# Three hops of slot 6 moved into the tail of layer 0, and batch 1's stacks sent ahead of the bulk loads

## The diff under test

FULL, PT and SEM of slot 6 no longer run in slot 4 but in the tail behind slot 3, after the text products of heads 16, 18 and 19, all in bank 5. SEMT of slot 6 stays in slot 4. DVE's rest of Q of slot 6, which stood behind the tail's second head, stands behind the first. On SP, batch 1's keys are stored and stacked before ctxT and xT of batch 2, batch 1's queries and the text of batch 1 follow, then batch 2's keys, and only then the loads for batch 3 and the constants.

```diff
+TAIL = {16: ("FULL", 6), 18: ("PT", 6), 19: ("SEM", 6)}
...
         for kind in ("FULL", "PT", "SEM", "SEMT"):
-            keys[kind] = [(kind, next2)]
+            if (kind, next2) not in TAIL.values():
+                keys[kind] = [(kind, next2)]
...
+            if s == B - 1:
+                for h in sorted(TAIL):
+                    self.hop[TAIL[h]] = (n, 5, used[5])
+                    used[5] += 1
                     n += 1
...
             first_to_stack()
-            for b in range(2, B):
+            keys_to_stack(1)
+            load_ctx(sp, 2)
+            load_x(sp, 2)
+            queries_to_stack(1)
+            load_text(1)
+            keys_to_stack(2)
+            for b in range(3, B):
                 load_ctx(sp, b)
                 load_x(sp, b)
             load(bo[:], "bo", loaded_late)
             load(ipmask[:], "ipmask", loaded_late)
             load(wvip[:], "wvip", loaded_w[0])
             load(wo[:], "wo", loaded_wo)
-            keys_to_stack(1)
-            queries_to_stack(1)
+            queries_to_stack(2)
             sp.dma_start(wq[:, 1:NL], t["wq"][:, 1:NL]).then_inc(loaded_wq[1], 16)
             load_later(0)
-            load_text(1)
-            keys_to_stack(2)
-            queries_to_stack(2)
             maxima_to_stack(1, 0)
...
# TensorE; ScalarE the same behind its square_norm
                     for h in quad_heads(QUADS - 1):
                         text_product(s, h)
+                        if h in TAIL:
+                            hop(TAIL[h])
...
# VectorE
                         copy_text(s, h)
-                        if h == H - 4:
+                        if h == H - 5:
                             for key in parts_at(B * H):
                                 hop(key)
+                        if h in TAIL and TAIL[h][0] == "FULL":
+                            hop(TAIL[h])
+                        if h - 1 in TAIL and TAIL[h - 1][0] == "FULL":
+                            full_stage(TAIL[h - 1], 1)
+                            full_stage(TAIL[h - 1], 2)
```

More of the change, by code:

```diff
@@ L369, in __init__ @@
                     used[bank] += 1
+                    n += 1
+            if s == B - 1:
+                for h in sorted(TAIL):
+                    self.hop[TAIL[h]] = (n, 5, used[5])
+                    used[5] += 1
                     n += 1
```

## The program it belongs to

```python
q = hidden_states @ Wq
k_text = text @ Wk
scores = jnp.einsum('bhqd,bhkd->bhqk', q_h, ip_k_h) * scale
text_probs = jax.nn.softmax(jnp.einsum('bqc,bkc->bqk', q, k_text) * scale, axis=-1)
q_sem = jnp.einsum('bqk,bkc->bqc', text_probs, text)
sem = jnp.einsum('bqc,bnc->bqn', q_sem, ip) * scale
fused = scores + SEM_SCALE * sem[:, None, :, :]
ip_probs = jax.nn.softmax(fused, axis=-1)
```

## The kernel as it stood

| | before |
|---|---|
| median of 3 runs | 626.79 us (624.75 to 627.04) |
| the profiled execution's own time | 623.39 us |
| its span in the trace | 621.6 us |
| PE busy | 553.0 us (89%) |
| DVE / ACT busy | 391.8 us (63%) / 397.2 us (64%) |
| POOL busy | 152.9 us (25%) |
| mean granted PE clock | 0.964 |

### Its profile

How to read it: one execution, slowest core, us unless ns; L and a number is a source line. 1 busy time by engine, 2 the same in 40 slices (tenths; PEclk the granted TensorE clock), 3 DMA queues, 4 the chain that set the end, 5 groups by cost and what they waited for, 6 DMA issues and landing times.

```text
span 621.6 us, 12418 instructions
## 1 busy us (share of the span) xinstructions
PE 553.0 (89%) x4140; PEld 364.8 (59%) x4140; DVE 391.8 (63%) x1585; ACT 397.2 (64%) x1003; POOL 152.9 (25%) x257
## 2 busy tenths in 40 slices
PE   8899989999999999997778868879898899888886
PEld 4667656676777777773444535446555565554544
DVE  4534557665455455437766998987767868778123
ACT  3875646655676568557755778876657766656762
POOL 5213012000200020014344576651311211112111
PEclk9998999999999999996886999899989999999999
DMA  7866244500450040005022141432432524210100
GB/s 201 189 157 176 61 87 102 129 4 21 141 128 8 17 111 7 8 17 116 8 67 62 35 102 56 88 98 67 111 78 71 131 51 111 69 28 12 27 2 21
DMA packets 61260, 46.31 MB, mean 74 GB/s; under 512 B 4482, under 2 KB 59722, under 8 KB 61198
## 3 DMA queue, kind: packets, MB, share of 16 engines
q1 hardware_dynamic: 60334, 44.81, 29.8%
q10 hardware_dynamic: 864, 0.71, 0.5%
HBM read 27.95 MB, written 17.55 MB: 73 GB/s over the span
## 4 chain that ended last, share of the span: by engine, by line
PE 61%; DVE 21%; ACT 10%; issue 5%; POOL 2%; DMA 1%; SPq 0%; DVEq 0%; ACTq 0%
PE bank L958 21%; DVE negmax L1491 8%; PE bank L966 8%; PE bank L871 5%; PE bank L927 5%; PE bank L987 4%; PE bank L1022 4%; ACT probs L1210 4%; PE bank L839 4%; DVE bank L1518 3%; DVE bank L1506 2%; PE bank L934 2%; DVE rest L1632 2%; PE bank L856 1%; PE bank L1058 1%
## 5 line engine op out<-in xcount | busy, mean ns | idle before, releaser
L1491 DVE TENSOR_REDUCE negmax<-bank 128x2 f32<-128x154 f32 (+3 forms) x600 | 187.5, 366 | 19.3 <-PE bank L839 18.7
L1210 ACT ACTIVATE probs<-bank 128x512 f32<-128x512 f32 x260 | 142.9, 595 | 46.8 <-PE bank L871 28.0
L958 PE MATMUL bank<-early_late,probs 128*128 128x269 f32 x640 | 167.7, 405 | 1.9 <-DVE parts_out L1529 1.7
L958 PEld LDWEIGHTS bank<-early_late,probs 128*128 128x128 f32 x640 | 115.9, 191 | 37.5 <-issue 11.0
L1257 ACT ACTIVATE bank<-bank 128x256 f32<-128x256 f32 x160 | 59.6, 373 | 60.9 <-PE bank L958 60.0
L871 PE MATMUL bank<-qstack,kstack 54*128 54x256 bf16 (+1 forms) x600 | 60.8, 280 | 34.2 <-ACT probs L1210 12.9
L871 PEld LDWEIGHTS bank<-qstack,kstack 54*128 54x128 bf16 (+1 forms) x600 | 18.9, 94 | 82.8 <-ACT probs L1210 46.1
L839 PE MATMUL bank<-kstack,qstack 48*128 48x256 bf16 x624 | 64.9, 278 | 2.0 <-issue 1.5
L1835 POOL TENSOR_TENSOR shared<-shared 128x512 f32<-128x512 f32 x40 | 51.4, 1287 | 54.6 <-ACT shared L1186 54.6
L1813 POOL TENSOR_TENSOR early_late<-vals_wide,colscale 128x26 f32<-128x26 f32 x80 | 17.2, 237 | 188.4 <-PE bank L958 184.7
L1529 DVE COPY parts_out<-bank 128x13 f32<-128x13 f32 x160 | 24.4, 167 | 55.1 <-ACT bank L1257 54.3
(11 more groups left out here) (132 smaller groups left out, 762.9 us busy)
## 6 DMA issues: line engine op xcount, KB each, us to landing
kstack<-k_dram SPq DMA_DIRECT2D x32, 240.0 KB
qstack<-q_dram SPq DMA_DIRECT2D x32, 240.0 KB, 4.4
k_dram<-ksplit SPq DMA_DIRECT2D x16, 240.0 KB, 3.8
q_dram<-qsplit SPq DMA_DIRECT2D x16, 240.0 KB, 2.3
k_dram<-ksplit SPq DMA_DIRECT2D x16, 160.0 KB, 2.7
q_dram<-qsplit SPq DMA_DIRECT2D x16, 160.0 KB, 2.0
early_late<-in_text SPq DMA_DIRECT2D x4, 512.0 KB
early_late<-in_text SPq DMA_DIRECT2D x4, 496.0 KB
```

Source lines behind the costliest of these rows:

```text
L958: ins = mm(out[:, 0:E + COLS], probs[:, n % 8, c, qt * P:(qt + 1) * P], text[:, batch(s) % 2, n % RING, c, 0:E + COLS], start=(c == 0), st ...
L1210: nc.scalar.activation(dst, source, ACT.Exp, scale=SCALE).then_inc(probs_ready, 1)
L1491: return nc.vector.tensor_reduce(dst[:, :, g:z], src[:, :, lo:hi].rearrange("p s (g k) -> p s g k", g=z - g), AX.X, ALU.max, negate=True)
```

## On the chip

Change in run time: +0.53%.

| | before | after |
|---|---|---|
| median of 20 runs each, same chips | 623.38 us (620.96 to 629.0) | 626.51 us (624.33 to 633.82) |
| ratio | | 1.0053, 95% interval 1.003 to 1.0077 |
| the profiled execution's own time | 623.39 us | 627.5 us |
| its span | 621.6 us | 625.7 us |
| PE busy | 553.0 us | 555.6 us |

What follows compares the result with a forecast made beforehand. The prediction took TensorE to bound layer 0, and VectorE and ScalarE to set the pace in slot 4. From 626.8 us, +3.4 for the start and -1.4 for tail and slot 4 gave 628.8 us, range 623.0 to 633.5.

Steps and rivals of the forecast that it cites:

- ctxT leaves near 32.3, TensorE waits 2 to 5 us, likely 4: Start, first half of K of slot 2: ctxT, sent behind batch 1's key stack, makes TensorE wait, likely +4 us.
- 2.5 us more for the lower clock behind the wait: Start, behind TensorE's new wait for batch 2's ctxT: a lower clock was estimated to add 2.5 us.
- The old wait of 1.50 us for batch 1's query stack and the slow stretch behind it go, 3.1 us: Start, before 46.90: earlier stacks remove TensorE's wait and the slow text matmuls after it, 3.1 us at most.
- The start in sum: Start: old wait removed -3.1, new wait for ctxT +4, lower clock +2.5, about +3.4 us.
- The tail costs 3.1 us: Tail behind slot 3: TensorE takes FULL, PT, SEM (1.4 + 0.4 + 0.9 us) plus 1.2 us of waits; 0.86 wait hidden.
- the 1.2 us for waits of TensorE for a bank, for squares and for pfull: Tail: estimated waits for a bank, for squares held up by the softmax, and for pfull, 1.2 us together.
- Slot 4 gives back 3.3 us: Slot 4: ScalarE's middle part of qsplit and its chain come about 2 us earlier; pfull and SEM leave, 1.3 us.
- the 1.3 us for pfull and SEM: Slot 4: pfull and SEM leave it, saving 1.3 us.
- TensorE still idles about 3 us in slot 4, so its clock stays low behind it: Slot 4: with TensorE idle about 3 us, the clock of 0.50 probably stays; if high, some 4 us would go.
- The forecast of -1.4 us for tail and slot 4: Tail and slot 4 together: +3.1 and -3.3 us, with a possible 4 us from a high clock; expected -1.4 us.
- the 1.2 us taken off for the chance of a high clock in slot 4: Slot 4: allowance within the expected -1.4 us for the clock staying high, which would save some 4 us.
- Within 0.5%: Whole kernel: time within 0.5% of before, chance 0.43, against faster 0.17 and slower 0.40.

## Afterwards

### Why the prediction was right, and where its sizes were not

The main cause of the outcome is the place of one load. SyncE works its list in order and waits on semaphores in it; in the new list the load of ctxT for batch 2 stands behind the storing, the landing and the stacking of batch 1's keys. It left at 31.98 us instead of 21.32, landed 5.4 us later, and TensorE, which wanted it near 34, stood idle 3.33 us; behind that wait its clock was about half until near 45 us, which cost another 3.31 us. With this load alone put ahead of the key stack, all else as changed, the kernel took 621.06 us against 624.37 of before (ratio 0.9954), and that wait was gone; with the order on SyncE alone changed it took 627.34 (ratio 1.0071). The Trainium skill says the same of the issuer (DMA: Bandwidth & Descriptors, Anatomy of one DMA — SWDGE (gpsimd) path): a semaphore wait happens on the issuing sequencer, before dispatch, not on the DMA engines. The trace agrees, as SyncE issued nothing from 29.49 to 30.73 and then the stack and ctxT.

Point by point:

- *ctxT leaves near 32.3, TensorE waits 2 to 5 us, likely 4.* Right: 31.98 and 3.33 us. The departure was good to 0.3 us.
- *2.5 us more for the lower clock behind the wait.* Right in kind, somewhat small: 3.31 us (the second half of K comes 7.21 us later than before, the first half 3.90). The granted clock fell from 1.00 to about 0.5, that is 1.2 GHz for 2.4, after the idle stretch, and eight text matmuls took 3.95 us for 2.08. With 26 matmuls of zeros in the wait the clock stayed at 1.00, the same eight took 2.08, and the kernel came to 623.16 us (ratio 0.9998): the clock is a cost of its own, nearly half of the loss at the wait, and it comes from TensorE standing idle. The Trainium skill (TensorE: Matmul & The Clock Gate, HAM oscillation — how this bites in real kernels) tells of the same chain: a wait for a DMA, the half rate, and a start into the next work at that rate. This trace agrees, with 0.52 in the 4 us behind the wait.
- *The old wait of 1.50 us for batch 1's query stack and the slow stretch behind it go, 3.1 us.* Right for the two profiled executions: behind the place of that wait the delay against before falls from 7.21 to 4.07 us, and no trace of a kernel with the new list has the wait. But it is not a constant: with SyncE's old list and the tail changed, another execution had 0.23 us of wait and no slow stretch. A single trace showed one draw of a wait that varies, and the sum counted it in full. The start in sum was forecast at +3.4 us and was +3.6 us in the traces, and +0.7% (4.4 us) when it was timed alone.
- *The tail costs 3.1 us.* Mis-sized: 2.02 us. The three products were as forecast; the 1.2 us for waits of TensorE for a bank, for squares and for pfull did not come. ScalarE did fall behind, with two squares back to back at 276.88 after the softmax, but no row of TensorE in the tail shows a wait for them.
- *Slot 4 gives back 3.3 us.* Mis-sized: 2.3 us. ScalarE's middle part of Q, the third part on GpSimd and the second steered scores came 2.04 us earlier in the slot, as forecast. Of the 1.3 us for pfull and SEM only about 0.2 is left at the scores of step 13. Two pairs of heads earlier, at the scores of 299.69 us (296.65 before), the slot had gained 2.86 us (299.69 - 281.89 = 17.80 for 296.65 - 275.99 = 20.66), with TensorE waiting 2.60 us for probs where it waited 1.20. Behind them 0.6 us was lost again: the value products took 1.68 us for 1.10, as the slow stretch now covered more of them.
- *TensorE still idles about 3 us in slot 4, so its clock stays low behind it.* Right in the pair: idle 2.77 us, and then a granted clock of 0.50 from 290 to 302 us. The forecast of -1.4 us for tail and slot 4 was -0.2 us by terms and the rest a chance that the clock would stay high, which did not come true. The traces give 2.02 - 2.27 = -0.25 us; timed alone the tail gave a ratio of 0.9967 (0.9929 to 1.0006), in which nothing and 4 us less both fit.

In sum +2.0 us was forecast and about +3.3 measured: the direction and the cause were right. The largest miss is the 1.2 us taken off for the chance of a high clock in slot 4; without it the forecast would have been +3.2. The terms of the tail (1.1 us too dear) and of slot 4 (1.0 us too much credit) were both off and cancelled, which is luck; so did the wait for ctxT, 0.7 us too long, and the clock behind it, 0.8 us too short. The time of 628.8 us also stood on a median of 3 runs of before, 626.8, where 20 runs gave 623.38; from that base the forecast would have been 625.4 us, against a measured 626.51. "Within 0.5%" had the larger chance, by a little, and the ratio came out at 0.53%, with an interval (0.3 to 0.8%) that lies on both sides of that line.

### What to carry to other kernels

Where one queue works a list in order, the place of a small load is set by every wait ahead of it: before moving an item forward, write for each item behind it the time at which it will now leave, and hold it against the time at which its consumer runs. Here one of the loads had no slack, and putting just this one first took the loss away: the ratio to before went from 1.0053 to 0.9954. Whether that gain over before is the new order's or the tail's is not shown, as the tail with the old order gave 0.9967 (0.9929 to 1.0006). In layer 0, where TensorE is the limit, its wait of 3.33 us cost twice, once itself and once by the clock behind it (3.31 us); a wait of 0.23 us cost only itself. And a wait of a microsecond or two on a DMA, read from one trace, should be seen in a second trace before it is put in a sum.

### What the runs showed that was not expected

The wait for the same transfer under the same list was 1.50 us in one execution and 0.23 us in another, and behind it the first took 3.75 us for eight matmuls that took 2.12 in the second; how often each happens was not measured. Single runs of the kernel before on one chip took 618.7 us at a mean clock of 0.974 and 627.9 us at 0.946, a spread wider than any of the effects studied. Matmuls of zeros in a wait paid for themselves: 26 of them (3.00 us busy) left the data's arrival near where it was (the first half of K started at 37.17 us for 37.38), and the ratio to before was 0.9998 where it was 1.0053 without them.
